# Ring copies, high parts and mode layouts moved between engines, and a mixing of wide matmuls, in a Fourier layer behind dynamic convolutions

## The edit

Convolutions: `b_ring(0, ...)` moves from VectorE's to ScalarE's order, between `hi(1)` and the copies of ring 1. The small matmuls move: `group_mean` behind conv 1 of step 27, `moments` behind conv 0 of 28, `hidden` and `logits` behind conv 0 and conv 2 of 29, with the vector operations that belong to them.

The diff, cut to what is spoken of:

```diff
-                step(n0, 27, ((group_mean, k1), None, (moments, k1)))
-                step(n0, 28, (None, None, (hidden, k1)))
-                step(n0, 29, (None, (logits, k1), None))
+                step(n0, 27, (None, (group_mean, k1), None))
+                step(n0, 28, ((moments, k1), None, None))
+                step(n0, 29, ((hidden, k1), None, (logits, k1)))
...
-                m, down = (k % NCH for k in (t, t - 1))
+                m, up, down = (k % NCH for k in (t, t + 1, t - 1))
                 hi(1, m, m if edges else None, n0 + t)
+                b_ring(0, up % SLOTS, n0 + (t + 1))
                 b_ring(1, m % SLOTS, n0 + t)
...
             def step(n0, t, x1_args=None, edges=False, extra=None):
-                m, up, down = (k % NCH for k in (t, t + 1, t - 1))
+                m, down = (k % NCH for k in (t, t - 1))
                 lo(1, m, m if edges else None, n0 + t)
-                if extra is not None and t != NCH:
+                if extra is not None and t not in (27, NCH):
                     extra[0](*extra[1:])
-                b_ring(0, up % SLOTS, n0 + (t + 1))
                 if t:
                     lo(2, down, down if edges else None, n0 + (t - 1))
-                if extra is not None and t == NCH:
+                if extra is not None and t in (27, NCH):
...
-                    if t == 27:
-                        take_moments(k1, nb)
...
-                    if t == 29:
+                    if t == 30:
                         norms_of(s1, pb)
...
+    r, m, y = ((0, ROWS, ROWS * k), (0, n, lo), (0, n, lo), (ROWS - n, n, ROWS * k + ROWS - n))[i]
+    engine.dma_start(dst(r, m), src(y, m)).then_inc(here, 16)
+    if m < ROWS:
+        r, y = ((n, M // 2), (n, 0), (0, M // 2))[i - 1]
+        engine.dma_start(dst(r, 1), src(y, 1)).then_inc(here, 16)
...
+            def store(half, s, last_n):
+                sp.wait_ge(f_ready, last_n + 3)
+                for m in range(2):
+                    for part in range(2):
+                        sp.dma_start(fv[m, part, s, :, 4 * half:4 * half + 4, :], fs[half][:, m, :, part * M:(part + 1) * M]
+                                     ).then_inc(f_out[half], 16)
+
+
+            def sample(s, before, n):
                 for g in range(8):
-                    sp.wait_ge(lo_ready, n + (2 * (8 + g - NX) + 2))
+                    sp.wait_ge(lo_ready, 2 * n + (2 * (8 + g - NX) + 2))
                     load(s, g)
+                    if isinstance(s, int):
+                        some_weights(g)
+                    if g == 4:
+                        store(0, before, n + 3)
+                    if g == 7:
+                        store(1, before, n + 7)
...
+            def some_weights(g):
+                load_weights(sp, w, g // 4, g % 4, w_raw[g // 4], w_here)
...
+        def copy_y(copy, wc, g):
+
+            made = b1[g % 2][:, wc, 0:4 * NH].rearrange("p (c k) -> p c k", c=4)
+            copy(y_mid[:, wc, 4 * g:4 * g + 4], made[:, :, NH - 1])
+            return copy(y[g % 2][:, wc], made[:, :, 0:M].rearrange("p c (t k) -> p t c k", t=2))
...
-                dve.wait_ge(hi_ready, n * 2 + (j + 1))
+                dve.wait_ge(hi_pool if j else hi_act, n + 1)
...
+                copy_y(nc.vector.tensor_copy, 0, g).then_inc(y_dve, 1)
...
+                pool.wait_ge(x_here[g % NX], use * 16)
+                pool.wait_ge(y_ps, n + 1)
+                pool.sem_inc(passed, 1)
+                nc.gpsimd.tensor_scalar(half_of(xh[g % NX], 1), half_of(xt[g % NX], 1), scale_now[even][:, 4 * g + 2:4 * g + 3],
+                                        None, ALU.mult).then_inc(hi_pool, 1)
...
+                nc.scalar.activation(half_of(xh[g % NX], 0), half_of(xt[g % NX], 0), ACT.Copy, scale=scale_now[even][:, 4 * g:4 * g + 1]
+                                     ).then_inc(hi_act, 1)
...
+                    if g < 8:
+                        take_y(g, n0 + g, s)
                     if g:
                         take_f(g - 1, n0 + (g - 1), s)
-                    if g in (4, 8):
-                        store(g // 4 - 1, n0 + (g - 1), s)
...
-            load_weights(act, w, 0, wt, w_here)
-            load_opposite(act, w, 0, wr, w_here)
...
+        wt = sb("wt", [P, M, T * C])
+        ft = sb("ft", [P, M, T, 2, S])
+        f_raw = [sb(f"f_raw{i}", [P, S, T, M]) for i in range(2)]
...
                 if k >= 2:
-                    sp.wait_ge(done, k - 1)
...
+                for part in range(2):
+                    for g in range(2):
+                        p = slice((2 * part + g) * C, (2 * part + g + 1) * C)
+                        rows = lambda r, n: f_d[g, part, :, :, r:r + n, :].rearrange("b i r x -> i b (r x)")
+                        to_rows = lambda r, n: f_raw[buf][p, :, r:r + n, :].rearrange("p b t x -> p b (t x)")
+                        own = 1 if g and not k else 0
...
+                        sp.dma_start(to_rows(own, T - own), rows(T * k + own, T - own)).then_inc(f_here[buf], 16)
+                if k >= 2:
+                    sp.wait_ge(re_ready, (k - 1) * NQ)
+                    sp.wait_ge(im_ready, (k - 1) * NQ)
+                    for i in range(4):
+                        load_weights(sp, w, k, i, raw[buf], w_here[buf])
...
-            def chunk(buf, n):
-                for kx in range(M):
-                    col = (kx % 16) * 2 * S
-                    for t in range(T):
-                        last = nc.tensor.matmul(bank[buf][kx // 16][t * C:(t + 1) * C, col:col + 2 * S], wt[buf][:, :, t, kx],
-                                                ft[buf][:, :, :, t, kx].rearrange("p g b -> p (g b)"), start=True, stop=True)
...
+            for n in steps:
+                pe.wait_ge(re_ready, n + 1)
+                pe.wait_ge(im_ready, n + 1)
+                pe.wait_ge(ft_dve, n + 1)
+                pe.wait_ge(ft_pool, n + 1)
+                if n >= 2:
+                    pe.wait_ge(taken_dve, n - 1)
+                    pe.wait_ge(taken_act, n - 1)
+                for x in range(XQ):
+                    kx = n % NQ * XQ + x
+                    last = nc.tensor.matmul(bank[n % 2][:, x, :], wt[:, kx, :], ft[:, kx].rearrange("p t g b -> p (t g b)"),
+                                            start=True, stop=True)
+                last.then_inc(made, 1)
...
+        def modes(engine, multiply, g, n):
...
+            src = f_raw[k % 2][:].rearrange("p b t x -> p x t b")[:, quarter(n)]
+            return multiply(ft[:, quarter(n), :, g, :], src[:, :, ::-1, :] if g else src, half_is[:, g:g + 1], None, ALU.mult)
...
+            for t in rows:
+                p = slice(t * C, (t + 1) * C)
+                last = copy(to[k % 2][p, :, quarter(n)], bank[n % 2][p, :, t * 2 * S:(t + 1) * 2 * S].rearrange("p x c -> p c x"))
+            last.then_inc(taken, 1)
...
+            def imaginary(n):
...
+                p, x0 = slice(2 * C, P), n % NQ * XQ
+                dst = wt[p].rearrange("p x (t o) -> p x t o", t=T)
+                src = raw[n // NQ % 2][p].rearrange("p (o t) x -> p x t o", t=T)[:, :, ::-1, :]
+                if x0 == 0:
+                    nc.vector.tensor_copy(dst[:, 0], src[:, 0])
+                    x0 = 1
+                x1 = (n % NQ + 1) * XQ
+                nc.vector.tensor_copy(dst[:, x0:x1], src[:, M - x0:M - x1:-1]).then_inc(im_ready, 1)
+
+            dve.wait_ge(masks, 1)
+            for n in range(NQ):
+                imaginary(n)
+                modes(dve, nc.vector.tensor_scalar, 1, n).then_inc(ft_dve, 1)
+            for n in steps:
+                take(dve, nc.vector.tensor_copy, (0,), n, taken_dve)
+                if n + NQ in steps:
+                    imaginary(n + NQ)
+                    modes(dve, nc.vector.tensor_scalar, 1, n + NQ).then_inc(ft_dve, 1)
...
+            def real(n):
+                weights_here(act, n)
+                p = slice(0, 2 * C)
+                nc.scalar.copy(wt[p, quarter(n)].rearrange("p x (t o) -> p x t o", t=T),
+                               raw[n // NQ % 2][p].rearrange("p (o t) x -> p x t o", t=T)[:, quarter(n)]).then_inc(re_ready, 1)
...
+            for n in steps:
+                take(act, nc.scalar.copy, (1, 2, 3), n, taken_act)
+                if n + NQ in steps:
+                    real(n + NQ)
+                if n >= NQ and n % NQ == 0:
+                    store(n // NQ - 1)
...
+            for n in range(NQ):
+                modes(pool, nc.gpsimd.tensor_scalar, 0, n).then_inc(ft_pool, 1)
+            for n in steps:
+                if n + NQ in steps:
+                    pool.wait_ge(made, n + 1)
+                    modes(pool, nc.gpsimd.tensor_scalar, 0, n + NQ).then_inc(ft_pool, 1)
```

252 lines of the change are left out of this document (114 added, 138 removed).

## The program it belongs to

```
x: [16, 32, 256, 256] f32
gn(v): group norm, 16 groups of 2 channels over the image
# layer 0: three 3x3 convolutions, whose weights are mixed per sample
gap   = gn(x).mean((2, 3))
coeff = softmax((relu(gap @ w_c1.T) @ w_c2.T).reshape(16, 32, 4) / 30, axis=2)
w_n   = sum_e coeff[b, o, e] * weight_n[e, o]          # n = 1, 2, 3
x     = x + conv(conv(conv(gn(x), w_1), w_2), w_3)     # padding 1, per sample
# layer 1: mixing of 64x64 Hartley modes
X     = dht2d(gn(x));  Xr = flip_periodic(X)           # of the middle 64x64 modes
total = einsum("bixy,ioxy->boxy", (X + Xr) / 2, weight)
      + einsum("bixy,ioxy->boxy", (X - Xr) / 2, flip_periodic(weight))
x     = x + dht2d(pad(total), inverse) + bias
```

## Where the time went without the edit

| | us |
|---|---|
| median of 3 runs | 4815.48 |
| lowest, highest | 4814.95, 4819.85 |
| the profiled execution | 4815.04 |
| its span, first to last instruction | 4813.2 |

### Its profile

The page is one execution under the profiler, slowest core; times in us unless marked ns, Lnnn a source line. Parts: engine busy times, 40 slices in busy tenths (PEclk is TensorE's granted clock), DMA queues, the critical chain, the costliest instruction groups (busy, mean ns, idle before and its releaser), DMA issues. The chain is left out here.

```text
span 4813.2 us, 126429 instructions
## 1 busy us (share of the span) xinstructions
PE 4398.2 (91%) x43186; PEld 2826.4 (59%) x43186; DVE 3683.3 (77%) x5717; ACT 2549.5 (53%) x4890; POOL 1726.5 (36%) x1963
## 2 busy tenths in 40 slices
PE   5999999999999999999999999995887677799998
PEld 2555555555555555555555545454777677688887
DVE  5877877878778787787877877777888799565555
ACT  2666666566566665666666656565787300233333
POOL 4455454554545545455454554544000000000000
PEclk9999999999999999999999999998999788899999
DMA  5867668676686766867767777679999798899999
GB/s 143 198 153 176 168 158 191 147 181 168 151 191 155 183 166 144 191 158 181 170 149 181 171 166 170 146 182 261 330 338 328 186 198 159 326 406 404 406 406 378
DMA packets 730995, 1042.38 MB, mean 217 GB/s; under 512 B 149184, under 2 KB 612832, under 8 KB 680928
## 3 DMA queue, kind: packets, MB, share of 16 engines
q1 hardware_dynamic: 658064, 1011.11, 75.8%
q10 hardware_dynamic: 72784, 29.63, 2.4%
HBM read 746.67 MB, written 293.88 MB: 216 GB/s over the span
## 5 line engine op out<-in xcount | busy, mean ns | idle before, releaser
L350 PE MATMUL bank<-ring_B,w_now 128*64 128x512 f16 (+1 forms) x14283 | 3091.0, 377 | 90.9 <-DVE ring_B L292 60.2
L350 PE MATMUL bank<-ring_A,w_now 128*64 128x512 f16 (+1 forms) x14283 | 3091.2, 377 | 0.0
L350 PEld LDWEIGHTS bank<-ring_B,w_now 128*64 128x64 f16 x14283 | 1547.5, 109 | 1517.7 <-issue 73.0
L350 PEld LDWEIGHTS bank<-ring_A,w_now 128*64 128x64 f16 x14283 | 1547.4, 109 | 0.0
L288 ACT COPY ring_B<-ring_A 64x516 f32<-64x516 f32 x1059 | 657.7, 621 | 944.3 <-DVE ring_A L574 906.0
L574 DVE SCALAR_TENSOR_TENSOR ring_A<-bank,ring_A 128x512 f16<-128x512 f32 (+1 forms) x1027 | 700.5, 682 | 463.8 <-ACT ring_A L418 444.1
L418 ACT ACTIVATE ring_A<-bank 128x512 f16<-128x512 f32 (+1 forms) x1027 | 603.0, 587 | 275.3 <-PE bank L350 273.0
L728 POOL TENSOR_TENSOR ring_A<-xn,ring_A 128x512 f16<-128x512 f32 x515 | 584.7, 1135 | 94.6 <-POOL xn L726 92.7
L1427 DVE SCALAR_TENSOR_TENSOR i_ot<-i_ob,i_bias_bc,i_xt 128x512 f32<-128x512 f32 x512 | 363.8, 747 | 294.8 <-DMA i_xt<-x 184.5
L1371 PE MATMUL i_ob<-i_back,i_u 128*128 128x256 f32 x2048 | 529.2, 381 | 10.8 <-DVE i_ot L1427 9.3
L290 ACT COPY ring_B<-ring_A 64x516 f32<-64x516 f32 x705 | 438.3, 622 | 8.1
(11 more groups left out here) (161 smaller groups left out, 5148.8 us busy)
## 6 DMA issues: line engine op xcount, KB each, us to landing
f_xt<-x SPq DMA_DIRECT2D x128, 1024.0 KB, 6.0
i_xt<-x SPq DMA_DIRECT2D x128, 1024.0 KB, 16.2
out<-i_ot SPq DMA_DIRECT2D x128, 1024.0 KB, 14.2
st_in_A<-in_x SPq DMA_DIRECT2D x65, 1024.0 KB, 7.4
st_in_B<-in_x SPq DMA_DIRECT2D x65, 1024.0 KB, 7.8
x_in_A<-in_x SPq DMA_DIRECT2D x324, 192.0 KB, 4.0
res_A<-in_x SPq DMA_DIRECT2D x324, 192.0 KB, 5.2
res_B<-in_x SPq DMA_DIRECT2D x324, 192.0 KB, 5.0
```

The lines of the kernel that those rows point to most:

```text
L350: last = nc.tensor.matmul(dst[64 * half:64 * half + 64, 0:nb * IMG], w_now[n][:, w, 64 * dx:64 * dx + 64], r[side][:, kind, s0:s0 + nb, dx ...
```

## Timing with the edit

New time over old: 0.9865, so faster.

The changed kernel takes **4753.5 us** (median of 4 runs, 4750.5 to 4754.2) against 4817.4 (4 runs, 4815.0 to 4819.9) for the kernel before in the same comparison: ratio **0.9865**, 95% interval 0.9852 to 0.9877. The prediction was 4759 us, in a range of 4690 to 4828. The total came out within 6 us, but its three terms didn't. The profile of the changed kernel gives the blocks, from the first instruction of each to its last, as follows. The last two columns are other kernels with the same code in that block.

What follows compares the result with a forecast made beforehand. Three stages were priced by what ends last: VectorE's ring copies in the convolutions, VectorE in the forward, TensorE and VectorE alternating in the mixing. 4815 - 42 + 51 - 65 = 4759 us, range 4690 to 4828.

Steps and rivals of the forecast that it cites:

- Convolutions, -42: Convolutions: moving ring 0's copies to ScalarE starts each next sample's second step 2.8 us sooner at 15 edges, -42 us.
- ScalarE's room: Convolutions: with ring 0's copies ScalarE's step is 5.5 us against TensorE's 5.85, so it fits with 0.3 to spare.
- I take nothing for them: Convolutions: the moved small matmuls (group mean, moments, hidden, logits) waited under a microsecond a sample, so no time was counted.
- Forward, +51: Forward: GpSimd making half the high parts costs +34 us over 14 samples, the weights at the start +17.
- The steady samples: Forward: a group of four channels takes 3.8 us, so a sample takes 30.9 us instead of 28.5.
- the exclusion: Forward: VectorE's low parts and GpSimd's multiplication lock each other out; a group is 3.9 to 4.15 us if always stopped.
- The rival at the full price: Forward: low parts, copies and GpSimd's operation run one after the other, 36.5 us a sample, 4837 us in all; chance 0.15.
- The start: Forward: weights of the mixing's first two chunks, queued behind sample 1's x loads, end that sample later, +17 us.
- at nothing: Forward: SyncE's stores, waiting ahead of later loads, cost nothing if hidden by loads under way, otherwise 0.5 us a group.
- The boundary: Forward: VectorE's 3.0 us idle between two samples disappears, since ScalarE has half the high parts and no stores to issue.
- the transfers end last: Forward: GpSimd's operation hides beside copies out of PSUM, transfers set 26.5 us a sample, 4697 us in all; chance 0.16.
- Mixing, -65: Mixing: contiguous operands free VectorE's frozen copies, then the transfers bind and the stage takes 264 us, -65 us.

## Looking back

### Why the prediction was right, and where not

**The whole.** Faster, 4753.5 for 4759. The mechanisms of the gains and of the loss are the ones named, but that the sum came so near is luck: the errors of the sizes cancelled, 12 us too much on the convolutions, 7 too much on the forward's loss, 6 too little on the mixing, and 5 that the inverse moves by itself. One of the prediction's own signs of being wrong came true, GpSimd's multiplication at well over 1.6 us; the rest of the forward made up for it.

**Convolutions, -42, measured -30.** ScalarE's room was right: it is busy for 2593 us of 3187, and TensorE's step is still 5.85 (between 300 and 440 us TensorE is busy for 140.00 of 140 us; before, for 139.33). The copies do give the gain, and their term was rather too small: with the norms back in their place the block gains 50 us, 42 at the least. (The two groups of rows are named the wrong way round there: ScalarE's loop stands in the earlier trace rows, GpSimd's chain in the earlier trace rows.) The step that failed is "I take nothing for them", on the small matmuls, and with them on `norms_of`, which feeds one of them. It has been put behind normalised chunk 30, and TensorE, at the hidden layer, waits for its result: 1.57 us in this row of its timeline, 0.6 to 1.8 and on average 1.2 a sample, and the block loses 20 us by the later place.

```profile
843.44 0.39 PE L331 MATMUL prep_ps<-gapb,wc1t 128*8 128x128 f32 x2 [1.57 <-POOL gapb L680]
```

A second cost was missed, and the same place brings it. I had followed the ring copies away from VectorE, but the copy that installs the weights stays there, and shares with GpSimd what the ring copies shared. The timeline of VectorE, GpSimd and TensorE of the changed kernel at one edge:

```profile
872.73 1.75 DVE L558 COPY w_now<-w_next 128x384 f16<-128x384 f16 x1
...
872.55 1.80 POOL L694 TENSOR_TENSOR mixed<-ex,coeff 128x768 f32<-128x768 f32 x1
...
874.53 0.63 PE L350 MATMUL bank<-ring_B,w_now 128*64 128x512 f16 x1 [2.35 <-DVE w_now L558]
```

The table of stretches for what follows, with the granted clock in the third column from the right:

```profile
874.50:878.00 3.50, 3.47 (x18) 1.57 (x20) 1.92 (x3) 2.58 (x5) 2.83 (x4) 0.54 1.11 216
```

The same copy took 0.24 us at 880.65, between two operations of GpSimd; here, beside one, it takes 1.75. TensorE waits 2.35 us, and then runs its next nine pairs at the lower of its two clocks (0.54 granted, a pair each 0.43 us, before the wait 0.217), which makes them 1.9 us longer. The copy and the wait are the same at all 16 edges. The low clock followed at 11 of them, and little of it reaches the total: those samples are 0.4 us longer on average than the others. With the norms back behind chunk 29 no copy of the installed weights takes over 0.91 us, TensorE waits 0.8 for it, and no edge is followed by the low clock; there the same copy, beside the same multiplication of GpSimd's (L694), took 0.20 (timeline of that kernel):

```profile
868.57 0.20 DVE L558 COPY w_now<-w_next 128x384 f16<-128x384 f16 x1
```

GpSimd's multiplication started at 868.56 there, 0.01 us ahead of the copy; in the changed kernel it started 0.18 us ahead. So the 20 us of the norms' place hold both waits; what decides whether the copy is stretched stays open.

**Forward, +51, measured +44.** Both parts were mis-sized. The steady samples: 30.9 us forecast, 29.7 measured, +1.1 a sample and not +2.4. Two errors met there. The price of GpSimd's operation was wrong by more than a factor of two: I scaled the two-operation form (512 elements, 775 ns), where the profile of before had the one-operation form as well, 192 elements in 731 ns (L705, in the mixed weights' rounding). Against that, the exclusion was softer than "one after the other". The low parts in the changed kernel take 1.27 to 2.14 us, never more, though GpSimd's operation lasts 2.85 (timeline of the changed kernel, GpSimd and VectorE):

```profile
3455.81 3.07 POOL L1104 TENSOR_SCALAR f_xh<-f_xt,f_scale_now 128x1024 f16<-128x1024 f32 x1 [0.58 <-DMA f_xt<-x]
...
3454.91 3.33 DVE L1058 SCALAR_TENSOR_TENSOR f_xl<-f_xt,f_scale_now,f_xh 128x1024 f16<-128x1024 f32 x2
3458.16 0.15 DVE L994 COPY f_y_mid<-f_b 128x4 f32<-128x4 f32 x1
```

The second of these two low parts runs from 3456.1 to 3458.2, wholly inside GpSimd's operation, and is stretched by 0.87 us, not by 2.85. The Trainium skill (SBUF — State Buffer, "Who interferes with whom") calls the shared ports an exclusive lock and says that a VectorE instruction with two SBUF inputs contends with a GpSimd one that reads SBUF; that the other is blocked for the whole instruction it says of VectorE's two-port modes, and the prediction took it for this pair too. In these rows the trace doesn't bear that out: the low part inside GpSimd's operation is held up by 0.87 us at most. The other way round the trace comes nearer to it. In the kernel with two operations, GpSimd's of 1.12 us takes 3.29 where it meets a pair of low parts, and these are not stretched:

```profile
3451.42 2.47 DVE L1058 SCALAR_TENSOR_TENSOR f_xl<-f_xt,f_scale_now,f_xh 128x1024 f16<-128x1024 f32 x2
...
3451.50 3.29 POOL L1104 TENSOR_SCALAR f_xh<-f_xt,f_scale_now 128x1024 f16<-128x1024 f32 x1 [2.67 <-DMA f_xt<-x]
```

The rival at the full price, 4.5 us a group, takes the blocking as whole and was too dear for that reason. The start: +17 forecast, +28 measured. The stores on SyncE that stand behind the weights, "at nothing" in the prediction and shown in its queue above, are one share of it; that they are the whole difference isn't shown.

The boundary went as forecast: of the 3 us that VectorE waited for ScalarE in each sample 1.2 are left (13.5 us in 11 waits between 3410 and 3730 us); the rival that then "the transfers end last" came true only where GpSimd was taken out, at 28.0 us a sample and not at 26.5.

**Mixing, -65, measured -71.** Right in each step that was tried: the hopping operands froze VectorE, and the transfers bind what is left, 258 us with them and 204 without most of the weights. GpSimd's half of the modes was under-priced here too (4.57 us on average for a forecast of 1.0 to 1.6; 146.15 us of GpSimd in the stretch above), VectorE's weights at 2.46 and 3.43 us on average, near the top of the bound and over it, ScalarE's at 3.76; in the transfers' shadow this cost nothing that the block's span shows.

### What to carry to other kernels

Price an operation by a row of the same form, not only of the same engine and name: on GpSimd the same multiplication took 2.85 us with one operation and 1.12 with two. When the copies that collide with GpSimd are moved off VectorE, look for the next one that stays; and when a small step is put later on one engine, follow who reads its result. Before giving work to a third engine in a block, look at the share of the transfers: with stores in rows of 256 bytes they need 28.0 us a sample, with rows of 512 bytes 27.2, against the 28.6 that was to be improved.

### What the runs showed of the hardware

- TensorE's matmuls froze VectorE's f32 copies: 1.20 us became 15.0 to 17.6 (once 5.8) while 128x32 f32 matmuls read both operands with a hop at every element, up to 4.4 beside the shorter bursts where only the moving one hopped, and stayed 1.20 where neither did. The matmuls themselves fell from 443 ns a record to 317 and 238.
- On GpSimd a multiplication by one factor took 2.85 us for 1024 elements and 0.69 for 192; with a second factor of 1.0 it took 1.12 and 0.35.
- A VectorE operation on two SBUF tiles that meets one of GpSimd's was stretched by 0.87 us at most, for GpSimd's lasting 1.12 or 2.85 us alone (1.27 to 2.14; in the kernel before, beside GpSimd's other work at the start of the block, once to 2.64); GpSimd's of 1.12 us was held up by 2.2 us beside a pair of VectorE's.
- Loads of the same 2 MB a chunk in rows of 256 bytes instead of 1 KB, in 16 transfers instead of 4, made the mixing 25 us longer over 8 chunks.
